# The attended rows of the last cross-attention as three fp32r products instead of one fp32 product

### What does this kernel compute?

```python
x = x + tanh(g_xattn[0]) * L0_xattn(layernorm(x), ctx, ctx, ...)
x = x + tanh(g_ffn[0])   * L0_ffn(layernorm(x), ...)          # attention, then experts
x = x + tanh(g_xattn[1]) * L1_xattn(layernorm(x), ctx, ctx, ...)
x = x + tanh(g_ffn[1])   * L1_ffn(layernorm(x), w1, w2)       # quantised

def L1_xattn(Q, K, V, ...):        # 16 heads of 64, INNER = 1024, no softmax
    Qn, Kn, Vn = layernorm(Q), layernorm(K), layernorm(V)     # same gain and bias
    qn, kn = l2norm(heads(Qn @ wq)), l2norm(heads(Kn @ wk))
    out = (qn @ kn^T) @ heads(Vn @ wv)
    x = Q + join(out) @ wo + bo
    return x + gelu(layernorm(x) @ w1 + b1) @ w2 + b2
```

### What does the change do?

gm and qT become pairs of fp32r tiles, high and low. ScalarE's copies now write the high halves (rounded to fp32r) and signal a new semaphore; VectorE waits for it, subtracts the high half from the bank and writes the low half, and signals what TensorE waits for. The attended rows are the products high-high, high-low and low-high. VectorE's new parts are f_g0 and f_g1 at their places in STEPS, and b_t0 and b_t1, which are new steps.

```diff
-    gm = tb("gm", [P, IK, D])
+    gm = [tb("gmh", [P, IK, D], F32R), tb("gml", [P, IK, D], F32R)]
...
-    qT = tb("qT", [P, TPB, IK, P])
+    qT = [tb("qTh", [P, TPB, IK, P], F32R), tb("qTl", [P, TPB, IK, P], F32R)]
...
-    STEPS = ("s_wq t0_stats b_q0 t0_i b_xo f_k t0_h b_n0 f_ks f_gather t0_g f_kn t0_scale t0_round b_q1 f_v "
-             "t0_gT f_m t0_y w_part b_n1 w_sum t0_out t1_stats f_me t1_i b_o b_o0 f_mix b_x0 b_o1 t1_h f_g0 t1_g "
+    STEPS = ("s_wq t0_stats b_q0 t0_i b_xo f_k t0_h b_n0 f_ks f_gather t0_g f_kn b_t0 t0_scale t0_round b_q1 f_v "
+             "t0_gT f_m t0_y w_part b_n1 w_sum t0_out t1_stats f_me b_t1 t1_i b_o b_o0 f_mix b_x0 b_o1 t1_h f_g0 t1_g "
              "b_x1 b_x f_g1 w_round0 b_h f_res w_round1 f_q f_x t1_scale t1_round b_y0 t1_gT f_xT g_ctx "
              "g_cn b_r0 b_y1 b_r1 g_cT t1_y t1_out").split()
...
+            def lo_of(dst, src, hi):
+                return dve.tensor_tensor(dst.rearrange("p c n -> p (c n)"), src,
+                                         hi.rearrange("p c n -> p (c n)").bitcast(F32), ALU.subtract)
+
+            def f_g(f, h):
+                dve.wait_ge(s["Gh"], 2 * f + h + 1)
+                cs = slice(4 * h, 4 * h + 4)
+                lo_of(gm[1][:, cs, :], front, gm[0][:, cs, :]).then_inc(s["Ge"], 1)
+
+            def b_t(n, tt):
+                dve.wait_ge(s["qTh"], n + 1)
+                lo_of(qT[1][:, tt, :, :], back, qT[0][:, tt, :, :]).then_inc(s["qTe"], 1)
...
-                act.activation(gm[:, 4 * h:4 * h + 4, :].rearrange("p c n -> p (c n)"), front, ACT.Copy)\
-                    .then_inc(s["Ge"], 1)
+                act.activation(gm[0][:, 4 * h:4 * h + 4, :].rearrange("p c n -> p (c n)"), front, ACT.Copy)\
+                    .then_inc(s["Gh"], 1)
...
-                act.activation(qT[:, tt, :, :].rearrange("p c n -> p (c n)"), back, ACT.Copy).then_inc(s["qTe"], 1)
+                act.activation(qT[0][:, tt, :, :].rearrange("p c n -> p (c n)"), back, ACT.Copy).then_inc(s["qTh"], 1)
...
-                        ins = pe.matmul(attended[tt], qT[:, tt, c, :], gm[:, c, :], start=(c == 0), stop=(c == IK - 1))
+                        for m, (a, b) in enumerate(passes):
+                            ins = pe.matmul(attended[tt], qT[a][:, tt, c, :], gm[b][:, c, :],
+                                            start=(c == 0 and m == 0), stop=(c == IK - 1 and m == 2))
```

More of the change, by code:

```diff
@@ L1322, in layer_1 @@
     wq_f = hT[:, :, :].rearrange("p c s -> p (c s)")
-    names = "wg wf wq wqh wql wb wt ctx gath cvar crstd cn cT cTe v ve k ks kss kr kn M Me G Ge xvar xrstd qvar qrstd xn xT xTe " \
-            "q qs qss qr qn qT qTe o ovar orstd x2 x2T x2Te h he y ye xTl " \
+    names = "wg wf wq wqh wql wb wt ctx gath cvar crstd cn cT cTe v ve k ks kss kr kn M Me G Gh Ge xvar xrstd qvar qrstd xn xT xTe " \
+            "q qs qss qr qn qT qTh qTe o ovar orstd x2 x2T x2Te h he y ye xTl " \
             "part sum tvar trstd ti tT tTe g ge gi gT gTe ty fin store".split()
@@ L1696, in _ @@
                 "b_q0": lambda i: b_q(TPB * i), "b_q1": lambda i: b_q(TPB * i + 1),
-                "b_n0": lambda i: b_n(TPB * i), "b_n1": lambda i: b_n(TPB * i + 1),
+                "b_n1": lambda i: b_n(TPB * i + 1),
                 "b_o0": lambda i: b_o(i, 0), "b_o1": lambda i: b_o(i, 1),
                 "b_x0": lambda i: b_x(i, 0), "b_x1": lambda i: b_x(i, 1), "b_h": b_h,
+                "f_g0": lambda f: f_g(f, 0), "f_g1": lambda f: f_g(f, 1),
+                "b_n0": lambda i: b_n(TPB * i), "b_t0": lambda i: b_t(TPB * i, 0),
+                "b_t1": lambda i: b_t(TPB * i + 1, 1),
                 "b_r0": lambda i: b_r(i, 0), "b_r1": lambda i: b_r(i, 1),
```

### Where does the old version spend its time?

The page is one execution under the profiler, slowest core; times in us unless marked ns, Lnnn a source line. Parts: engine busy times, 40 slices in busy tenths (PEclk is TensorE's granted clock), DMA queues, the critical chain, the costliest instruction groups (busy, mean ns, idle before and its releaser), DMA issues. The chain is left out here.

```text
span 1218.8 us, 19523 instructions
## 1 busy us (share of the span) xinstructions
PE 956.4 (78%) x6305; PEld 701.5 (58%) x6321; DVE 682.7 (56%) x1596; ACT 366.8 (30%) x653; POOL 277.6 (23%) x302
## 2 busy tenths in 40 slices
PE   4689888798888885189999556889898888889763
PEld 4567566566555543177777423657575666757551
DVE  2323456555555413756666425767677767777643
ACT  2023343244444431133333112122322333232221
POOL 3031122100113200412222023242515232341200
PEclk9668899799999967599999877899999999999885
DMA  6100111001111100312122360000000001000000
GB/s 191 59 23 11 55 31 53 10 11 37 37 39 55 51 10 22 112 54 68 56 65 64 109 224 8 13 16 5 21 3 17 3 17 37 22 22 5 9 5 9
DMA packets 37212, 50.57 MB, mean 41 GB/s; under 512 B 6893, under 2 KB 29853, under 8 KB 37021
## 3 DMA queue, kind: packets, MB, share of 16 engines
q1 hardware_dynamic: 31965, 34.00, 8.4%
q0 software_dynamic: 5184, 15.73, 4.5%
HBM read 35.51 MB, written 9.44 MB: 37 GB/s over the span
## 5 line engine op out<-in xcount | busy, mean ns | idle before, releaser
L378 DVE TENSOR_REDUCE at_negmax<-ps 128x4 f32<-128x1024 f32 (+1 forms) x96 | 104.0, 1084 | 144.4 <-PE ps L595 143.9
L472 ACT ACTIVATE a_pt<-ps 128x1024 f32<-128x1024 f32 (+1 forms) x96 | 98.0, 1023 | 88.3 <-PE ps L582 88.1
L595 PE MATMUL ps<-at_k,at_q 32*128 32x256 f32 x512 | 76.8, 419 | 6.7 <-DVE at_negmax L378 6.7
L503 POOL TENSOR_TENSOR rstd<-var,minus_half 128x2 f32<-128x2 f32 x16 | 11.3, 709 | 304.8 <-DVE var L337 304.8
L582 PE MATMUL ps<-at_q,at_k 32*128 32x256 f32 x512 | 78.2, 435 | 1.1 <-ACT a_pt L472 1.1
L1119 ACT ACTIVATE e_g<-ps,e_b 128x128 f32<-128x128 f32 x160 | 45.8, 369 | 93.6 <-PE ps L1080 93.6
L1055 POOL DMA_INDIRECT e_xs<-mo_rows,e_ids x40 | 38.1, 953 | 131.7 <-PE ps L1064 119.9
L1089 PE MATMUL ps<-moe_w,e_gTh 128*128 x320 | 63.3, 296 | 3.4 <-DVE e_gTl L1152 3.2
L1874 PE MATMUL ps<-c_xT,c_w 128*128 128x256 f32 x256 | 60.1, 396 | 3.6 <-DVE c_xT L1474 3.6
L1072 PE MATMUL ps<-moe_w,e_xTh 128*128 x160 | 55.0, 425 | 9.7 <-issue 7.7
L1881 PE MATMUL ps<-c_w,c_hT 128*128 128x256 f32 x256 | 58.8, 383 | 3.9 <-ACT c_hT L1746 3.9
(11 more groups left out here) (305 smaller groups left out, 2161.8 us busy)
## 6 DMA issues: line engine op xcount, KB each, us to landing
moe_raw<-in_moe_w POOLq DMA_DIRECT2D x12, 512.0 KB, 4.2
y_slots<-e_ys SPq DMA_DIRECT2D x40, 128.0 KB, 1.7
at_q<-at_qk SPq DMA_DIRECT2D x32, 64.0 KB
mo_rows<-a_tmp SPq DMA_DIRECT2D x8, 256.0 KB, 2.1
moe_raw<-in_moe_w SPq DMA_DIRECT2D x4, 512.0 KB, 5.7
c_w<-in_l_w SPq DMA_DIRECT2D x2, 1024.0 KB, 12.6
out<-x SPq DMA_DIRECT2D x16, 128.0 KB, 1.7
x<-in_x SPq DMA_DIRECT2D x1, 1536.0 KB, 7.1
```

Source lines behind the costliest of these rows:

```text
L378: dve.tensor_reduce(dst, src, X, ALU.max, negate=True).then_inc(s["maxe"], 1)
L472: act.activation(pt[0:k.NK, r % PT, :, :], ps[0:k.NK, b:b + 2, :], ACT.Exp, scale=float(k.hd) ** -0.5)\
L595: ins = pe.matmul(bank(MX + j)[:, o * w:(o + 1) * w], q[f % 3][band(g), c, tt * P:(tt + 1) * P], keys(f, c, g), start=True, stop=True)
```

### How long did it take before?

| | |
|---|---|
| median of 3 runs | 1237.5 us |
| profiled execution | 1220.55 us, span 1218.8 us |
| busy, whole span | PE 956.4 (78%), DVE 682.7 (56%), ACT 366.8 (30%), POOL 277.6 (23%) |
| busy from 940 to 1000 us | PE 53.09, DVE 44.04, ACT 17.09, POOL 18.41; granted clock 1.00 |
| attended rows, L1857 | PE MATMUL x256, 58.1 us busy, 386 ns mean |
| queries, L1840 | fp32r, three products of 512 columns where there was one |

### What was expected?

The prediction took in-order TensorE, 87% busy in the last layer, as bound by when its products may start. Two waits and a 0.6 us subtraction gave 8.7 us per sample, 61 us over seven: 1297 us, range 1274 to 1320.

### Faster or slower?

New time over old: 1.0707, so slower.

The changed kernel takes 1319.3 us (median of 4 runs, 1313.6 to 1326.78) against 1231.6 us for the kernel before in the same comparison (median of 4 runs, 1223.55 to 1242.06): 1.0707 times, 95% interval 1.0617 to 1.0797. It is slower, by 88 us.

What follows compares the result with a forecast made beforehand.

Steps and rivals of the forecast that it cites:

- The wait ahead of the second query product: Last layer: first query tile's low half follows the keys' scaling; second query product starts near 982.8 not 977.5, values' 4.1 us later.
- this shift: The values' product's 4.1 us delay, kept near 4.3 us at the layer norm by the second query tile's low half.
- The wait ahead of the FFN: VectorE takes the last G quarter's low half before reading out x2T, so readout and FFN start 3.9 us later.
- the first G group's subtraction: VectorE's subtraction for the first half of G, put at 0.6 us per sample.
- The 11 us of TensorE's shorter products: Attended rows: three fp32r products take 0.36 us against 0.44 us in fp32, saving 0.09 us x 128.
- the cost of a sample: Last layer: 8.7 us more per sample, counted for the seven samples that have a successor to overlap with: 61 us.
- the last sample: The sample without a successor to overlap with changes by 1 us or less.

### Why was the prediction right, and where it was short?

The forecast was slower, 1297 us in a range of 1274 to 1320; 1319.3 us lies 0.7 us inside it. The growth was forecast at 60 us (from 1237.5 us, the median of three runs) and measured at 88 us (from 1231.6 us). So the range held in part by luck: the same growth from 1231.6 us would have given 1291 us.

**The main cause** is where two of VectorE's four new subtractions stand in its order, not how much they add. With the same work and only those two moved (the first query tile's behind the keys' sums, the second G group's behind the readout of x2T, the FFN's input) the kernel took 1260.5 us: 59 of the 88 us came back.

**The wait ahead of the second query product** was forecast to start it near 2.6 us behind the keys' scaling, where it had been 2.64 us ahead; it starts 2.41 us behind. The values' product behind it was forecast 4.1 us later. It starts 7.1 us behind the start of the keys' scaling (986.71 to 993.83), where it was 1.3 us: 5.8 us later, of which 1.8 us are slower query products and 4.0 us the wait. The forecast that this shift lasts until the layer norm held as well: VectorE adds the first attended rows 14.5 us behind the start of the values' product, and 14.6 us before the change. Moving this subtraction alone gave 1289.7 us, 30 us back.

**The wait ahead of the FFN.** Its start was forecast 3.9 us later, and 0.6 us more for the first G group's subtraction. From the second tile's normalised rows to the FFN it was 2.48 us before (947.37 to 949.85) and is 5.90 us now (1014.74 to 1020.64): 3.4 us. The first group's subtraction adds 0.4 us: from VectorE's addition of the second tile's attended rows to that tile's normalised rows it was 2.06 us, now 2.45 us. Both were forecast a little too high. Moving the second group's subtraction alone gave 1302.3 us, 17 us back.

**The 11 us of TensorE's shorter products** were called eaten by the shift. Run alone, without low halves and their subtractions, the three fp32r products gave 1236.0 us against 1229.5 us: nothing is won even when nothing is added. VectorE reaches the attended rows behind its own queue, at the same distance as before, and TensorE waits afterwards. The size forecast for a product, 0.36 us for three against 0.44 us, held: sixteen took 5.9 us instead of 7.07 us. The Trainium skill, "FP8 and Floating Point Precision", section "TensorE Precision Notes", has true fp32 as four passes through the array, high and low halves each with each. An estimate from that page is that three passes cost three quarters; the trace has 0.35 us from start to start of three against 7.07 / 16 = 0.44 us, which is 0.8, and the measurement decides.

**The step that fell short** is the cost of a sample, forecast at 8.7 us and measured at 11.4 us, because a wait was priced as a wait only and the clock was put at nothing. What comes behind each of the two waits runs at 1.2 GHz: in the sample looked at, twelve query products took 4.7 us instead of 2.9 us and the FFN's first group 8.75 us instead of 7.07 us, 3.5 us together. With the waits' ends left as they were and only filled with products that nobody reads, a sample fell from 66.6 to 63.9 us and the kernel to 1296.3 us, so 23 of the 88 us are the clock's. These 23 us and the 59 us of the place overlap, since a wait that is gone costs no clock either. The 63.9 us are 8.7 us above the kernel before, which is the forecast for the waits alone, but not quite for its reasons: the clock still falls now and then in the filled kernel (granted clock 0.97 from 800 to 1100 us). In a sample of it that ran at full clock (951.2 to 1013.8) the time is 62.6 us against 54.7 us (961.1 to 1015.8), so 7.9 us more, close to the 7.8 us that the measured waits add up to (4.0, 3.4 and 0.4 us).

The Trainium skill, "TensorE: Matmul & The Clock Gate", section "HAM oscillation — how this bites in real kernels", describes a loop in which each wait makes the next burst start at the slow clock, paid again in every iteration. The trace agrees on the price: in every steady sample of the changed kernel the second query products took 4.2 to 5.2 us, for 2.9 us at full clock. On where the clock falls it is less simple: in the sample looked at it fell at 982.9 us, 1.7 us before the first wait began, and stayed at 0.50 through the wait.

**The rest.** About 8 us come ahead of the first sample: 39.4 us became 48.0 us from the last part's first transposes to those of its first sample. The forecast had nothing for this stretch, and 1 us or less for the last sample. There VectorE takes both subtractions for G ahead of the first sample's layer norm, which it used to compute while G was still being made. The stretch stays as long when the two subtractions are moved, as both for G still stand ahead of that norm (50.1 us up to the first xTl, the low half of the queries' input; 50.7 us unmoved, 41.7 us before), and with the shorter products alone it is 42.7 us (714.51 to 757.23). So it is a part of the 28 us by which the kernel with both subtractions moved lies above the one before. What makes up the other 20 us is only partly shown: its trace has 1.27 us of waiting for the next sample's layer norm and 0.9 us for the second query tile's low half per sample, a stretch at half clock in most samples, and in two of them slower query products. None of these was taken away alone.

### What carries over to other kernels?

On engines that run in order, a new step costs what the steps behind it are waited for, so place it where its inputs are ready and nobody waits for what stands next; here the place decided 59 of 88 us. Price a wait of several microseconds on TensorE with the slower products behind it, which added 23 us here. And before splitting products to save TensorE's time, see who waits for their end: 1.2 us less per sample brought nothing, since VectorE came to the result late anyway.

### What did the runs show of the hardware that was not expected?

Useless work paid: some 7 us more of products per sample made the kernel 23 us faster than with the same waits left empty, and the granted clock from 800 to 1100 us rose from 0.88 to 0.97.

The clock also falls behind shorter and broken gaps. With both subtractions moved it went to 0.50 after 951 us, although TensorE had been idle only for 1.26 us and 1.15 us with a short transpose between; the kernel before has 0.95 us and 1.14 us at the same place and stays at 1.00. The eight transposes behind it took 1.97 us instead of 1.25 us. The lengths of these two gaps don't decide it alone: in one sample of the changed kernel they are 0.70 us and 1.15 us (912 to 914 us) and the clock fell behind them, and with the waits filled they are 1.03 us and 1.15 us (963 to 965 us) and it stayed at 1.00. With only the G subtraction moved, the clock fell in a wait of 2.33 us that the changed kernel has as well, at 1.00 there. So taking one wait away can move the fall of the clock to the next one, and the gains of single repairs don't add up: 30 us and 17 us alone, 59 us together.
